# Depthwise convolutions as 32x32 diagonal blocks in tiles of the array

## The diff under test

Each 128x128 diagonal becomes four 32x32 diagonal blocks, and each product becomes four, one for each block; a block is addressed by the partitions that it reads (rows of the array) and writes (columns of the array). Two channel groups are worked at a time, each into its own PSUM bank, and in the second the output blocks are turned by 32 partitions, so that eight different tiles of the array are in use. The weights that come behind the convolution are laid out in the turned order on the host. In the FFN all eight groups go through TensorE, and the taps on ScalarE and VectorE are gone. The diagonals are smaller and have buffers of their own, loaded near the start; those of the first Mamba layer are made by one GpSimd operation in place of four. A convolution now waits for both halves of its input, and the silus for both of its halves. ORDER is arranged anew around this.

```diff
-            def convolve(v, half):
+            def convolve(v, odd):
...
-                pe.wait_ge(conv_in_ready, 2 * v + half + 1)
-                for e in (2 * half, 2 * half + 1):
-                    for c in range(CONV):
-                        mm = pe.matmul(half_bank(half)[:, e % 2 * W:(e % 2 + 1) * W], conv_diag[:, e * CONV + c, :],
-                                       conv_in[layer(v)][:, e, tile(v) * W + c:tile(v) * W + c + W],
-                                       start=(c == 0), stop=(c == CONV - 1))
+                pe.wait_ge(conv_in_ready, 2 * v + 2)
+                for c in range(CONV):
+                    for i in range(GRID):
+                        for half in range(2):
+                            e, j = 2 * half + odd, (i + half) % GRID
+                            rows_of = slice(i * TILE, (i + 1) * TILE)
+                            mm = pe.matmul(half_bank(half)[j * TILE:(j + 1) * TILE, odd * W:(odd + 1) * W],
+                                           conv_diag[layer(v)][rows_of, e * CONV + c, :],
+                                           conv_in[layer(v)][rows_of, e, tile(v) * W + c:tile(v) * W + c + W],
+                                           start=(c == 0), stop=(c == CONV - 1))
...
+            def taps_of(t, c):
+
+                at = settled(t)
+                for odd in range(2):
+                    for k in range(TAPS):
+                        for i in range(GRID):
+                            for turn in range(2):
+                                e, j = c * KH // 2 + 2 * turn + odd, (i + turn) % GRID
+                                rows_of = slice(i * TILE, (i + 1) * TILE)
+                                mm = pe.matmul(tap_bank(t, e)[j * TILE:(j + 1) * TILE, tap_at(t, e)],
+                                               ffn_diag[rows_of, e * TAPS + k, :], hidden[rows_of, e, at.start + k:at.stop + k],
+                                               start=(k == 0), stop=(k == TAPS - 1))
+                return mm
+
...
             def tap(c):
 
-                pe.wait_ge(tap_diag_loaded, 32)
                 wait_copied(PAIRS * TILES)
-                pe.wait_ge(hidden_ready, 2 * TILES - 1)
...
+                pe.wait_ge(hidden_ready, 2 * TILES - 1 + c)
+                pe.wait_ge(silu_ready, 2)
+                if c:
+                    pe.wait_ge(peak_step, 1)
+                taps_of(TILES - 1, c).then_inc(tapped, 1)
...
             def silus(v):
 
+                act.wait_ge(conv_ready, 2 * v + 2)
                 for e in range(KE):
-                    act.wait_ge(conv_ready, 2 * v + e // 2 + 1)
...
-            def middle_tap(t, c):
...
-            def outer_taps(t, c):
...
-    ("invert_sums", 1), ("dve_copy_probs", 1, 5), ("tap_first", 0), ("unscale", 0, 1), ("quantise_weights", 1, 1),
-    ("turn_recip", 1), ("turn_probs", 1, 7), ("copy_recip", 1), ("copy_probs", 1, 6), ("spread_recip", 1),
-    ("copy_probs", 1, 7), ("quantise_weights", 1, 2), ("middle_tap", 0, 2), ("weigh_values", 1, 1),
-    ("copy_recip_rows", 1), ("table", 12), ("normalise_o", 1), ("silu_first", 0), ("outer_taps", 0, 2),
-    ("project_o", 1), ("middle_tap", 0, 3), ("outer_taps", 0, 3), ("tap_first", 1), ("add_o", 1), ("silu_first", 1),
-    ("root_2", 1), ("silu_hidden", 0), ("turn_hidden", 0, 0), ("largest", 0, 0), ("turn_hidden", 0, 1), ("norm_2", 1),
...
+    ("invert_sums", 1), ("dve_copy_probs", 1, 5), ("unscale", 0, 1), ("quantise_weights", 1, 1), ("turn_recip", 1),
+    ("turn_probs", 1, 7), ("copy_recip", 1), ("copy_probs", 1, 6), ("spread_recip", 1), ("tap_first", 0),
+    ("copy_probs", 1, 7), ("quantise_weights", 1, 2), ("weigh_values", 1, 1), ("copy_recip_rows", 1), ("table", 12),
+    ("silu_first", 0), ("silu_first", 1), ("normalise_o", 1), ("project_o", 1), ("tap_first", 1), ("add_o", 1),
+    ("root_2", 1), ("turn_hidden", 0, 0), ("turn_hidden", 0, 1), ("norm_2", 1), ("quantise", 1), ("largest", 0, 0),
```

More of the change, by code:

```diff
@@ L75 @@
 TABLES = (SILU, SOFTPLUS, EXP) * VISITS + (SILU,)
+TILE = 32
+GRID = P // TILE
 W_X_IN = 0
@@ L83 @@
 W_ALOG = W_CB + KE
-W_IN_ALL = W_ALOG + KE * N
+W_I32 = W_ALOG + KE * N
+W_IN_ALL = W_I32 + TILE
 W_Z = 0
@@ L94 @@
     ("statistics", 0), ("root", 0), ("normalise", 0), ("turn_x", 0), ("more_constants",), ("copy_hT", 0),
[L95 to L102, removed]
+    ("tap_diagonals", 0), ("negative_A", 0), ("project_x", 0, 0), ("project_x", 0, 1), ("copy_x", 0, 0),
+    ("statistics", 1), ("sort_heads",), ("copy_x", 0, 1), ("table", 0), ("convolve", 0, 0), ("convolve", 0, 1),
+    ("root", 1), ("clear_values",), ("sum_weights", 0), ("silus", 0), ("project_rows", 0), ("table", 1),
+    ("copy_rows", 0), ("project_dt", 0), ("turn_rows", 0), ("spread_rows", 0), ("softplus", 0), ("table", 2),
+    ("scale_x", 0), ("b_diagonals", 0), ("turn_dtx", 0), ("copy_spread", 0), ("copy_dtxT", 0), ("mask_off",),
+    ("normalise", 1), ("unit_input", 0, 0), ("unit_decay", 0, 0), ("project_keys",), ("unit_input", 0, 1),
+    ("unit_decay", 0, 1), ("unit_input", 0, 2), ("turn_x", 1), ("unit_decay", 0, 2), ("project_values",),
     ("scan", 0, 0), ("copy_keys",), ("scan", 0, 1), ("project_z", 0), ("copy_values",), ("scan", 0, 2),
@@ L108 @@
     ("unit_input", 0, 6), ("unit_input", 0, 7), ("add_unit", 0, 0), ("copy_x", 1, 0), ("scan", 0, 5),
-    ("add_unit", 0, 1), ("copy_x", 1, 1), ("unit_decay", 0, 8), ("convolve", 1, 0), ("quantise_weights", 0, 1),
-    ("unit_input", 0, 9), ("unit_decay", 0, 9), ("convolve", 1, 1), ("scan", 0, 6), ("table", 3),
+    ("add_unit", 0, 1), ("copy_x", 1, 1), ("unit_decay", 0, 8), ("quantise_weights", 0, 1), ("unit_input", 0, 9),
+    ("unit_decay", 0, 9), ("convolve", 1, 0), ("convolve", 1, 1), ("scan", 0, 6), ("table", 3),
     ("quantise_weights", 0, 2), ("weigh", 0, 4), ("add_unit", 0, 2), ("silus", 1), ("project_rows", 1),
@@ L134 @@
     ("scan", 1, 8), ("unit_input", 1, 10), ("project_x", 2, 1), ("copy_x", 2, 0), ("unit_decay", 1, 10),
-    ("convolve", 2, 0), ("add_carry", 1, 9), ("weigh", 1, 4), ("scan", 1, 9), ("copy_x", 2, 1), ("unit_decay", 1, 11),
-    ("weigh", 1, 5), ("add_unit", 1, 4), ("convolve", 2, 1), ("table", 6), ("weigh", 1, 7), ("silus", 2),
+    ("add_carry", 1, 9), ("weigh", 1, 4), ("scan", 1, 9), ("copy_x", 2, 1), ("unit_decay", 1, 11), ("weigh", 1, 5),
+    ("add_unit", 1, 4), ("convolve", 2, 0), ("convolve", 2, 1), ("table", 6), ("weigh", 1, 7), ("silus", 2),
     ("carry_over", 1, 3), ("project_rows", 2), ("add_carry", 1, 10), ("unit_input", 1, 12), ("scan", 1, 10),
@@ L157 @@
     ("unit_input", 2, 11), ("copy_x", 3, 0), ("copy_x", 3, 1), ("scan", 2, 9), ("unit_decay", 2, 11),
-    ("convolve", 3, 0), ("weigh", 2, 5), ("scan", 2, 10), ("unit_decay", 2, 12), ("unit_input", 2, 12),
-    ("scan", 2, 11), ("add_unit", 2, 4), ("unit_decay", 2, 13), ("add_unit", 2, 5), ("add_unit", 2, 6),
-    ("unit_input", 2, 13), ("scan", 2, 12), ("convolve", 3, 1), ("table", 9), ("weigh", 2, 8), ("weigh", 2, 7),
+    ("convolve", 3, 0), ("convolve", 3, 1), ("weigh", 2, 5), ("scan", 2, 10), ("unit_decay", 2, 12),
+    ("unit_input", 2, 12), ("scan", 2, 11), ("add_unit", 2, 4), ("unit_decay", 2, 13), ("add_unit", 2, 5),
+    ("add_unit", 2, 6), ("unit_input", 2, 13), ("scan", 2, 12), ("table", 9), ("weigh", 2, 8), ("weigh", 2, 7),
     ("scan", 2, 13), ("silus", 3), ("unit_input", 2, 15), ("project_rows", 3), ("weigh", 2, 11), ("add_unit", 2, 7),
@@ new lines @@
+    ("silu_first", 0), ("silu_first", 1), ("normalise_o", 1), ("project_o", 1), ("tap_first", 1), ("add_o", 1),
+    ("root_2", 1), ("turn_hidden", 0, 0), ("turn_hidden", 0, 1), ("norm_2", 1), ("quantise", 1), ("largest", 0, 0),
+    ("largest", 0, 1), ("turn_tokens", 1), ("scale_first",), ("copy_tokens", 1), ("linear_1", 1, 0),
+    ("linear_1", 1, 1), ("unscale", 1, 0), ("scale_rows", 0), ("unscale", 1, 1), ("quantise_hidden", 0, 0),
+    ("quantise_hidden", 0, 1), ("tap", 0), ("tap", 1), ("silu_tapped", 0), ("silu_tapped", 1), ("turn_hidden", 1, 0),
@@ L220 @@
+    ("turn_hidden", 1, 1), ("turn_edge",), ("largest", 1, 0), ("largest_edge",), ("largest", 1, 1), ("scale_hidden",),
     ("scale_rows", 1), ("quantise_hidden", 1, 0), ("linear_2", 0), ("quantise_hidden", 1, 1), ("linear_2", 1),
@@ L248, in decoder_block @@
     w_out = [sb(f"w_out{k}", [P, KE, D]) for k in range(LAYERS)]
-    conv_diag = sb("conv_diag", [P, KE * CONV, P])
+    conv_diag = [sb(f"conv_diag{k}", [P, KE * CONV, TILE]) for k in range(LAYERS)]
     skip_diag = [sb(f"skip_diag{k}", [P, KE, P]) for k in range(LAYERS)]
@@ L301, in decoder_block @@
     rows = sb("rows", [P, 3, D])
+    ffn_diag = sb("ffn_diag", [P, KH * TAPS, TILE])
     taps = sb("taps", [P, KH, TAPS + 1])
@@ L621, in pair_bank, with tap_bank, tap_at @@
         return ((d_bank + bank + u_ps + d_bank)[u] if t else bank[u % 2])
-    first_bank = (bank[1], d_bank[0])
+    def tap_bank(t, e):
+        return ([bank[1], y_ps[0]] + d_bank + [bank[1], u_ps[1]])[2 * t + e // 2]
+    def tap_at(t, e):
+        n = P + 2 * t - 1
```

(118 more changed lines are left out.)

17 lines of the change are left out of this document (1 added, 16 removed).

## The program it belongs to

```python
# mamba: every channel has its own four taps
xc, z = jnp.split(jnp.einsum('bld,ed->ble', x, in_w), 2, axis=-1)
xp = jnp.pad(xc, ((0, 0), (D_CONV - 1, 0), (0, 0)))
xc = sum((xp[:, k:k + Ln, :] * cw[:, k] for k in range(D_CONV))) + cb
xc = jax.nn.silu(xc)
dbl = jnp.einsum('ble,re->blr', xc, xp_w)
...
# ffn: every hidden channel has its own three taps
h = bit_linear(x, w1)
h = depthwise_conv1d(h.transpose(0, 2, 1), conv_w, conv_b)
h = jax.nn.silu(h.transpose(0, 2, 1))
return bit_linear(h, w2)
```

## Baseline

| what | value |
|---|---|
| time, median of 3 (lowest to highest) | 229.43 us (228.81 to 230.07) |
| the profiled execution: its time / its span | 229.04 us / 227.3 us |
| TensorE busy, matmuls | 204.8 us, 90% of the span |
| VectorE busy | 166.2 us, 73% |
| ScalarE busy | 152.0 us, 67% |
| GpSimd busy | 127.0 us, 56% |
| TensorE's share of the chain that ended last | 75% |
| Mamba convolutions on TensorE, L772 | 17.4 us, 7% of that chain |
| mean granted clock of the slowest core | 0.858 |

### One profiled run, no edit

The page is one execution under the profiler, slowest core; times in us unless marked ns, Lnnn a source line. Parts: engine busy times, 40 slices in busy tenths (PEclk is TensorE's granted clock), DMA queues, the critical chain, the costliest instruction groups (busy, mean ns, idle before and its releaser), DMA issues.

```text
span 227.3 us, 3854 instructions; the slowest of 8 cores (211.2 to 227.3 us)
## 1 busy us (share of the span) xinstructions
PE 204.8 (90%) x1265; PEld 158.4 (70%) x1265; DVE 166.2 (73%) x282; ACT 152.0 (67%) x446; POOL 127.0 (56%) x164
## 2 busy tenths in 40 slices
PE   4899999998999999899999797899999999987780
PEld 1686779875978987796988586568766646764640
DVE  1144769789979278889944988599757688877955
ACT  2374999799867898688869872699544167641500
POOL 3820575889898858998976787789501200000002
PEclk9999988888888888888888887788888888999998
DMA  6980899479700029000005910000000000000001
GB/s 144 282 255 11 155 270 312 140 205 229 236 5 0 0 54 226 27 0 0 3 3 80 253 66 0 0 0 3 0 0 0 3 0 3 3 0 0 3 0 46
DMA packets 8151, 17.14 MB, mean 75 GB/s; under 512 B 914, under 2 KB 5666, under 8 KB 7492
## 3 DMA queue, kind: packets, MB, share of 16 engines
q1 hardware_dynamic: 7716, 16.60, 27.6%
q10 hardware_dynamic: 416, 0.31, 0.5%
HBM read 16.58 MB, written 0.33 MB: 74 GB/s over the span
## 4 chain that ended last, share of the span: by engine, by line
PE 75%; DVE 11%; ACT 6%; issue 4%; DMA 1%; POOL 1%; POOLq 0%; DVEq 0%; ACTq 0%
PE y_ps L898 13%; PE u_ps L877 9%; PE bank L772 7%; PE bank L756 4%; PE bank L924 3%; PE y_ps L1022 3%; PE y_ps L792 3%; PE y_ps L731 3%; PE bank L996 2%; PE bank L829 2%; PE bank L801 2%; PE u_ps L731 2%; PE bank L1008 2%; ACT c_rows L1333 2%; PE y_ps L857 2%
## 5 line engine op out<-in xcount | busy, mean ns | idle before, releaser
L1871 POOL TENSOR_TENSOR u_sb<-dtx,b_rows 128x512 f32<-128x512 f32 x40 | 52.0, 1305 | 18.7 <-DVE state L1463 9.4
L1895 POOL TENSOR_TENSOR weighted<-state,c_rows 128x512 f32<-128x512 f32 x40 | 51.6, 1297 | 13.0 <-PE y_ps L898 10.2
L1463 DVE TENSOR_TENSOR_SCAN state<-d_ps,u_sb 128x512 f32<-128x512 f32 x40 | 47.9, 1208 | 6.1 <-POOL u_sb L1883 4.3
L1286 ACT ACTIVATE d_ps<-dt,negA 128x127 f32<-128x127 f32 x160 | 48.6, 357 | 2.0 <-DVE state L1463 2.0
L898 PE MATMUL y_ps<-ident,weighted 128*128 128x128 f32 x256 | 41.2, 311 | 0.0
L898 PEld LDWEIGHTS y_ps<-ident,weighted 128*128 128x128 f32 x256 | 34.5, 159 | 4.1 <-issue 1.4
L1909 POOL TENSOR_TENSOR ln_rstd<-ln_var,minus_half 128x1 f32<-128x1 f32 x8 | 4.9, 616 | 56.2 <-DVE ln_var L1548 56.2
L1463 DVE TENSOR_TENSOR_SCAN u_ps<-decay,u_ps 128x512 f32<-128x512 f32 x24 | 29.2, 1219 | 5.4 <-PE u_ps L877 2.3
L877 PE MATMUL u_ps<-b_diag,dtxT 128*128 128x256 f32 x96 | 30.0, 443 | 2.4 <-DVE weighted L1477 1.7
L1286 ACT ACTIVATE decay<-dt,negA 128x127 f32<-128x127 f32 x96 | 30.4, 392 | 0.0
L877 PEld LDWEIGHTS u_ps<-b_diag,dtxT 128*128 128x128 f32 x96 | 19.3, 220 | 8.0 <-DVE weighted L1477 2.4
(11 more groups left out here) (252 smaller groups left out, 348.7 us busy)
## 6 DMA issues: line engine op xcount, KB each, us to landing
c_rows<-bc_rows_dram SPq DMA_DIRECT2D x4, 1024.0 KB, 10.1
state<-in_ffn_w SPq DMA_DIRECT2D x2, 1024.0 KB, 13.4
b_rows<-bc_rows_dram SPq DMA_DIRECT2D x2, 640.0 KB, 6.0
w_mix<-in_w_mix SPq DMA_DIRECT2D x2, 512.0 KB, 10.3
w_out<-in_w_out SPq DMA_DIRECT2D x2, 512.0 KB, 14.8
conv_diag<-in_tap_diag SPq DMA_DIRECT2D x1, 1024.0 KB, 13.1
b_rows<-bc_rows_dram SPq DMA_DIRECT2D x2, 384.0 KB, 7.1
conv_diag<-in_ffn_diag SPq DMA_DIRECT2D x1, 768.0 KB, 12.5
```

Source lines behind the costliest of these rows:

```text
L1286: a = nc.scalar.activation(hold(g)[0][:, e, n, 1:], dt[v % 2][:, chunk(s) + e, 1:], ACT.Exp, scale=negA[layer(v)][:, chunk(s) + e, k:k + 1])
L1463: nc.vector.tensor_tensor_scan(into, decays, u, 0.0, ALU.mult, ALU.add).then_inc(scanned, 1)
L1871: nc.gpsimd.tensor_tensor(u_sb[g % INPUTS][:, :, :, :], dtx[v % 2][:, chunk(s):chunk(s) + 2, :].unsqueeze(2).to_broadcast([P, 2, 2, W]), b ...
L1895: nc.gpsimd.tensor_tensor(weighted[g % RING][:, :, :, :], state[:, slot(s), :, :].rearrange("p (e n) l -> p e n l", e=2), c_rows[v % 2][:, ...
```

## Expected

Where the convolutions run, TensorE was taken to set the pace, 90% busy with three quarters of the chain of waits. The sum was 229.4 - 3.6 - 1.5 + 1.5, about 226; predicted 226.0 us, range 220.5 to 232.0.

## On the chip

New time over old: 0.9928, so faster.

| | before | after |
|---|---|---|
| median of 11 runs | 229.57 us | 227.55 us |
| lowest to highest | 228.81 to 230.16 us | 226.69 to 229.14 us |
| ratio, 95% interval | | 0.9928 (0.9906 to 0.9951) |
| the profiled execution: its time / its span | 229.04 / 227.3 us | 229.14 / 226.3 us |

The changed kernel is 0.7% faster, some 1.7 us. The profiled execution of the changed kernel is the slowest of its 11.

The account below looks back on a forecast made before the run.

Parts of the forecast that it names:

- Mamba convolutions: Mamba layers: 128 small records at 24 ns, 3.1 us per convolution, saving 1.2 us in each of the last three visits: -3.6 us.
- The first visit: First Mamba convolution: no gain counted, since it now waits for both input copies and all silus wait for both halves.
- First FFN tile: First token tile: VectorE freed of outer taps and peak search around output projection and normalisation, 1.5 us less.
- Last taps: Second FFN tile: 192 records at 24 ns, 4.6 us, then four silus behind the second half; some 1.5 us more.
- The side that I named for slower: Blocks overlap no better than strips, 37 ns; convolutions save nothing, last taps 7.1 us, end near 233 us; slower 0.25.

## Review

### Why the prediction was off

The direction was right and the gain half of what was forecast: 226.0 us was forecast, 3.4 us less, and 227.55 measured, a ratio of 0.993, some 1.7 us less.

**Main cause of the measured outcome.** At the granted clock of 0.81 that most cores had in the scans, TensorE sets their pace (in the kernel before it is busy 67 of 70 us there, the other engines 57 to 60), and the Mamba convolutions on 32x32 blocks (2.35 us in place of 4.27) bring the attention forward by 3.1 us on the slowest core. The last FFN taps, 192 short records one after another, run TensorE out of instructions: it stands still for up to 1.82 us in the middle of them, and on some cores the clock behind that is 0.50. This takes back 0.5 to 3.5 us, 1.8 in the median core. That it is the supply of instructions is shown by a kernel with 128 more instructions ahead of the taps: on all eight cores the pause moved from record 89 to record 152. With the Mamba part alone, measured at nearly full clock, the same convolutions gave nothing in the whole (ratios 1.003, 0.992 to 1.014, and 1.019, 1.010 to 1.028, in two measurements), and the FFN part alone cost 1.1% (0.0 to 2.2). There the stretch from the first projection of q, where the attention starts, to the product with the second FFN matrix went from 72.1 us to 73.0 to 75.0, so the FFN part is a loss, and what is gained comes from the convolutions at the low clock.

**Mamba convolutions, 3.6 us forecast, 3.1 measured on the slowest core, core 7.** I had put a small record at 24 ns, between the 37 of the attention's products on four column strips and the 17 of a full overlap. It measured 18.4 at 0.81 (128 in 2.35 us) and 15.9 at full clock (127 in 2.02). A convolution so saves 1.9 us instead of 1.2, but the path kept less. By visits, core 7 gained 1.4, 0.8, -0.1 and 0.9 us. The first visit, which I counted as nothing, gave most: its convolution takes 2.02 us instead of 3.57. The third gave nothing: in the changed kernel a product of GpSimd holds TensorE until the convolution, and two silus stand behind it, since they now wait for both halves. Two errors nearly cancelled. The Trainium skill, in "TensorE: Matmul & The Clock Gate", section "Part 3: Packing small matmuls — row/col tiling", says that products in different tiles of the array overlap and start about 4 ns apart; here the overlap is there, and the spacing between records is 16 to 18 ns, with a new weight load for every one.

**First FFN tile, 1.5 us forecast, 0.6 measured on core 7 and 0.8 in the median.** This term was put at twice its size. I had expected VectorE to add the output projection at once and the search for the peak to be out of the way, and both came true: with the outer taps and the peak's search out of VectorE's way, the stretch from the last output projection to the product behind it went from 9.25 to 7.54 us, 1.7 less. What I left out stands ahead of it: the first half of the new first taps is put on TensorE in front of the output projection, and TensorE stops at an edge of a block of instructions there as well, for 0.6 us on core 7. From the first projection of q to the last output projection it took 1.1 us more on core 7 and 0.4 more on core 0, which has no gap there.

**Last taps, 1.5 us lost forecast, 3.5 lost on the slowest core, 1.8 in the median.** This is the step that failed. I had put 192 records at 24 ns and 4.6 us, one behind the other, with nothing between them. At 16 ns they take about 3.1 us, and on the two cores where the pause is only 0.5 us the loss is 0.5 us. I priced each record by the array and its weight load alone, and did not ask where the instructions come from; the pause, 1.8 us, and the clock of 0.50 behind it, 1.4 us, stood nowhere in the sum. That the median core's loss is near the forecast is luck: records 1.5 us too dear against a pause that I did not have. A product and its weight load are two instructions, so at 16 ns for both a block of 256 lasts 2 us. From the start of a block's transfer until TensorE goes on, 2.2 to 2.8 us passed in every trace that has the pause. With 128 instructions put ahead, the pause moved by 63 records on all cores, as the edge of the block did. In the changed kernel the gap was 0.5 us where the transfer began 0.7 to 1.0 us before the taps, and 1.8 to 2.1 where it began 0.7 us after their start.

The Trainium skill, in "Runtime: NRT & Kernel Launch", section "Instruction fetch mechanics", says that instructions are refilled in blocks of 16 KiB, 256 instructions, and that crossing a block's edge is mostly hidden. The packets of 16 KB and the moved pause agree with the first; in this burst the second does not hold, with up to 1.82 us of TensorE idle.

**The side that I named for slower** was that small records would cost 37 ns because of their weight loads. They did not. What came near to turning the result was something else, the supply of instructions; and the clock, which I had not asked about at all: measured at nearly full speed the changed kernel was 0.9 to 1.2% slower than the kernel before.

What stays open: why the transfer starts 1.4 to 1.7 us earlier on cores 0 and 2 of one execution than on the other six, and why the clock fell to 0.50 on three cores only. And that the Mamba part alone would be 1.3% faster at 0.81 (3.1 us of 229.6, an estimate) was not run at that clock; it rests on the traces of both kernels, which up to the attention differ in that part alone.

### What to carry to other kernels

When large products are cut into many small ones that overlap, price the instructions as well as the array: count how many the burst has, how fast it eats them, and compare with the 2.2 to 2.8 us that passed here from the start of a block's transfer until TensorE went on. The place decides what such a stop costs: in a Mamba convolution, where other engines held the path, one of 1.3 us cost under 0.1 us; in the last taps, where TensorE is the path, it cost its whole length and more. Before a gain on TensorE is booked, look at the same stretch on a core with another granted clock: at 0.81 TensorE was the busiest engine by far, at 1.00 four engines were equal and 7 us less of its work were worth nothing. A pause costs more than its length when the clock falls behind it.

### What was not expected of the hardware

- TensorE can stop for want of instructions inside a run of products with no wait: 1.82 us behind record 89 of 192, at an edge of 256 instructions, with gaps of 1.8 to 2.1 us between starts on six of eight cores.
- In one execution the same program has this pause long on six cores and short on two; the cores' spans differ by up to 4.6 us.
- After the pause the granted clock was 0.50 for 3.1 us on core 7 (a gap of 2.09 us between starts), and stayed at 1.00 on core 3 (a gap of 1.81 us): from the last product with the first FFN matrix to the product with the second it took 14.48 and 12.81 us.
- A record of a 32x32 block takes 293 ns and a new one started every 16 to 18 ns, each with its own weight load.
- Waits that are met already are not free on TensorE: 128 such instructions, spread over eight places, went with an attention stage 8.9 us longer, a part of it by a granted clock of 0.83 to 0.85.
